# Causal and cross-attention masks added by 64 by 64 corners and by spare contraction rows, in a two-branch transformer kernel

**Profiler page.** The page is one execution under the profiler, slowest core; times in us unless marked ns, Lnnn a source line. Parts: engine busy times, 40 slices in busy tenths (PEclk is TensorE's granted clock), DMA queues, the critical chain, the costliest instruction groups (busy, mean ns, idle before and its releaser), DMA issues.

```text
span 863.4 us, 14508 instructions
## 1 busy us (share of the span) xinstructions
PE 739.5 (86%) x6032; PEld 342.8 (40%) x6034; DVE 524.6 (61%) x858; ACT 407.2 (47%) x547; POOL 60.8 (7%) x107
## 2 busy tenths in 40 slices
PE   4677899897788998977889998878899989899997
PEld 1424453333344433333444343334443325354443
DVE  4799943556969435579674355997734564742412
ACT  2107586452364864434657644255774536342200
POOL 4101100010110000110100001110000000000000
PEclk9759999999999999999999999999999999999999
DMA  3513311211130121211301303021022000000000
GB/s 105 166 31 121 131 41 47 63 53 50 53 95 30 43 70 37 80 35 45 92 30 44 101 4 103 12 80 38 32 69 62 20 25 17 1 1 0 1 12 12
DMA packets 30974, 44.26 MB, mean 51 GB/s; under 512 B 7076, under 2 KB 22948, under 8 KB 30654
## 3 DMA queue, kind: packets, MB, share of 16 engines
q1 hardware_dynamic: 26558, 31.91, 12.4%
q0 software_dynamic: 4352, 11.44, 4.3%
HBM read 12.48 MB, written 0.52 MB: 15 GB/s over the span
## 4 chain that ended last, share of the span: by engine, by line
PE 55%; DVE 27%; ACT 7%; issue 4%; DMA 4%; SPq 3%; POOL 0%; another core or an unknown queue 0%; ACTq 0%; DVEq 0%; POOLq 0%
DVE mx L1526 16%; PE wide L1077 11%; PE wide L1183 6%; PE wide L842 4%; ACT prob L1255 4%; PE wide L858 4%; PE wide L922 3%; PE wide L1191 3%; PE wide L923 3%; PE wide L1045 2%; PE wide L930 2%; PE wide L1013 2%; PE wide L1096 2%; DMA qstack<-part 2%; SPq L709 2%
## 5 line engine op out<-in xcount | busy, mean ns | idle before, releaser
L1526 DVE TENSOR_REDUCE mx<-wide 128x2 f32<-128x768 f32 (+4 forms) x240 | 234.5, 1031 | 87.4 <-PE wide L955 44.2
L1255 ACT ACTIVATE prob<-wide 128x1024 f32<-128x1024 f32 (+1 forms) x224 | 216.0, 1023 | 93.4 <-PE wide L1027 59.9
L949 PE MATMUL wide<-kstack,qstack 64*128 64x512 bf16 (+3 forms) x512 | 69.9, 329 | 27.7 <-DVE mx L1526 12.3
L1077 PE MATMUL wide<-prob,va 128*32 128x512 f32 (+3 forms) x1024 | 75.5, 435 | 10.7 <-ACT prob L1255 4.8
L1013 PE MATMUL wide<-qstack,kstack 64*128 64x384 bf16 (+3 forms) x512 | 64.0, 315 | 20.8 <-DVE mx L1526 19.1
L858 PE MATMUL wide<-ident_bf 128*128 128x512 bf16 x284 | 70.7, 388 | 5.0 <-issue 5.0
L1259 ACT ACTIVATE oa<-wide 128x512 f32<-128x512 f32 x64 | 38.4, 600 | 60.5 <-PE wide L1077 60.5
L955 PE MATMUL wide<-tri_q,ident_halves 64*128 64x128 bf16 (+2 forms) x704 | 62.8, 261 | 0.0
L1219 ACT ACTIVATE ra<-wide,eps 128x512 f32<-128x512 f32 x34 | 23.3, 684 | 72.7 <-PE wide L842 52.5
L1027 PE MATMUL wide<-tri_k,ident_halves 64*128 64x256 bf16 (+1 forms) x640 | 57.4, 259 | 0.0
L1183 PE MATMUL wide<-qstack,wv_t 128*128 128x512 f32 x128 | 56.0, 593 | 0.1
(11 more groups left out here) (198 smaller groups left out, 1000.5 us busy)
## 6 DMA issues: line engine op xcount, KB each, us to landing
qstack<-part SPq DMA_DIRECT2D x96, 128.0 KB
kstack<-part POOLq DMA_DIRECT2D x48, 128.0 KB, 2.7
od<-oa SPq DMA_DIRECT2D x16, 256.0 KB, 2.4
on<-oa POOLq DMA_DIRECT2D x16, 256.0 KB, 2.7
w<-in_w SPq DMA_DIRECT2D x4, 832.0 KB, 4.9
wv_t<-in_wv SPq DMA_DIRECT2D x1, 2048.0 KB, 10.6
w<-in_w SPq DMA_DIRECT2D x4, 320.0 KB, 2.8
w<-in_w SPq DMA_DIRECT2D x4, 256.0 KB, 3.5
```

The source lines that it names most:

```text
L949: pe.matmul(slot[:, o:o + keys], QST[b][r, i0 + k, t * P:(t + 1) * P], KST[b][r, i0 + k, 0:keys], start=(k == 0), stop=False, skip_group_c ...
L1077: mm = pe.matmul(W.at(u, l)[32 * j:32 * j + 32, kt * P:L], operand, probs, start=(kt == 0), stop=(kt == NT - 1 or s == "cvalues"))
L1255: nc.scalar.activation(PR[0:rows, E.buffer(piece, l), :], W.at(piece, l)[0:rows, :], ACT.Exp, scale=SCALE).then_inc(W.free(piece, l), 1)
L1526: v.tensor_reduce(MX[b][:, p, t, :, i:i + n], banks.rearrange("p a (h k) -> p a h k", k=k), AX.X, ALU.max).then_inc(W.free(piece, l), 1)
```

**Old kernel.**

| what | value |
|---|---|
| profiled execution, its own time | 865.19 us |
| its span | 863.4 us |
| PE busy | 739.5 us (86%), 6,032 matmuls |
| DVE busy | 524.6 us (61%) |
| ACT busy | 407.2 us (47%) |
| mean granted TensorE clock | 0.963 |
| 30 to 60 us: DVE busy, PE busy | 29.25 us, 18.05 us of 30 |
| 60 to 90 us: DVE busy, PE busy | 29.14 us, 24.36 us of 30 |
| 240 to 330 us: DVE, PE, ACT busy | 50.61, 78.72, 55.33 us of 90 |
| matmuls without use (L858) | 284, 70.7 us busy |

**Task.**

```python
i = jnp.arange(L)
causal_bias = jnp.where(i[None, :] <= i[:, None], 0.0, NEG)[None, None]     # NEG = -1e30
j = jnp.arange(S)                                                           # S = 77 keys
allowed = (j[None, None, :] <= seg_ids[:, :, None]) & (j[None, None, :] > seg_ids[:, :, None] - LOOKBACK)
cross_bias = jnp.where(allowed, 0.0, NEG)[:, None]

def sdpa(q, k, v, bias):                                                    # 16 heads of 8 channels
    scale = q.shape[-1] ** (-0.5)
    s = jnp.einsum('bhqd,bhkd->bhqk', q, k) * scale + bias
    p = jax.nn.softmax(s, axis=-1)
    return jnp.einsum('bhqk,bhkd->bhqd', p, v)

for l in range(N_LAYERS):
    ...
    o = merge_heads(sdpa(q, k, v, causal_bias)) @ Wo[l].T + bo[l]
    x = x + o
    ...
    oc = merge_heads(sdpa(qc, kc, vc, cross_bias)) @ Wo_c[l].T
    x = x + oc
    ...
    x = x + jax.nn.silu(h3 @ Wg[l].T) * (h3 @ Wu[l].T) @ Wd[l].T
```

**Patch.** The triangle of a causal block is now stored and added in 64 by 64 corners of its 128 by 128 block: four matmuls again, each with 64 contraction rows and 64 output partitions, on a quarter of the array, over 64 columns for each block where it was 128. The part of the block that no corner covers, and the cross mask of the last keys, goes into the contraction rows of the stacks that were zero: these rows are chosen by small matmuls at the start (`rows`), copied by ScalarE and stored into the stacks by DMA on SyncE (`spare_rows`, 16 partitions where `extra_rows` wrote 8). The cross mask of the first 64 keys is added by two matmuls where it was four; in the maxima the mask table is now the stationary side and 64 columns for each head are moved where it was 77. The mask of the last of the 77 keys enters through the row of maxima (`last_key_columns`). VectorE builds two mask tables instead of four. The pieces' lengths in the planner are lowered, PERIOD is 276.5 in place of 266.6, and every offset of SHIFT is a new number.

```diff
-PERIOD = 266.6
-BEHIND = 28.7
+PERIOD = 276.5
+BEHIND = 28.6
 PATIENCE = 0.2
 SHIFT = dict(
-    c2s=5.3, cscores0=18.0, cscores1=-1.3, csmax0=23.0, csmax1=-57.7, cvalues0=6.6, cvalues1=1.0, dense=32.3,
-    down=2.4, edown=-21.2, ffn=-4.2, fill=12.3, gate=-8.8, heads1=-3.7, heads2=-16.7, high0=13.4, high1=21.6,
-    high2=-7.8, kchigh=58.2, kclow=10.6, kvc=-0.6, late=11.2, low0=-28.0, low1=21.2, low2=12.1, masks=50.0,
-    mean=-3.6, moe=-10.4, mrow11=0.8, mrow20=7.8, mrow21=-18.0, nf=-9.1, norm1=-3.9, norm2=16.6, norm3=-149.9,
-    ocproj=18.4, oproj=-17.1, out=52.3, p1t=-1.7, p2t=-18.8, permute2=-28.7, qc=-6.3, rope0=10.5, rope1=-3.2,
-    router=-2.1, s1=-24.9, s2=-0.4, s2c0=-12.3, scores0=-2.4, small=34.4, smax0=1.2, spread=-16.9, vals=17.9,
-    values0=27.4, values1=4.1, var=-42.2, w1=12.4, w3=-19.5, xkc=3.5, xks=10.9, xqc=-18.5, xqs=11.2, xvc=9.9,
-    xvs=11.6)
+    c2s=-51.3, cscores0=31.0, cscores1=-6.4, csmax0=78.1, csmax1=0.8, cvalues0=-14.9, cvalues1=-13.6,
...
-        return n * (t + 3) * P / 2400 + 0.015, 2 * n * (t + 1) * P * 1.04e-3 + 0.065
+        return n * ((t + 1) * P + HALF) / 2400 + 0.015, 2 * n * (t + 1) * P * 1.04e-3 + 0.065
...
-            pe, dve = unit(t, k) if n == 1 else (0.41, 0.71)
+            pe, dve = unit(t, k) if n == 1 else (0.25, 0.71)
...
-                pe = (0.33 if v < 2 else 0.44) if n == 1 else 0.65
+                pe = (0.255 if v < 2 else 0.28) if n == 1 else 0.44
...
-        def extra_rows(eng, stack, src, landed):
-
-            eng.dma_start(stack[MROW:P:MSTEP, :, :], src).then_inc(landed, 16)
+        def spare_rows(eng, stack, r, src, landed):
+
+            if src.shape[0] == SPARE:
+                src = src.rearrange("x (o t) -> x o t", o=1).broadcast_to([SPARE, PAIRS, src.shape[1]])
+            eng.dma_start(stack[r:P:STEP, :, :], src).then_inc(landed, 16)
...
+            sp.wait_ge(s_zeros, N_ZEROS)
+            sp.wait_ge(s_copied, 2)
+            for b in range(B):
+                spare_rows(sp, KST[b], MROW, KROWS[:, :], s_rows)
+                spare_rows(sp, QST[b], MROW, FILL[:, :], q_landed[b])
...
-            for stack in KST:
-                extra_rows(sp, stack, ONES, s_ones)
-            extra_rows(sp, KCST, ONES[:, 0:B * S], s_ones)
+            sp.wait_ge(s_copied, 4)
+            for r in range(2):
+                spare_rows(sp, KCST, MROW + r, KCROWS[:, r, :], s_kcrows)
...
-                    extra_rows(sp, QST[b], FILL[:, :], q_landed[b])
+                    if l == 0 and at[0] == 2:
+                        sp.wait_ge(s_mask, N_MASK)
+                        spare_rows(sp, QST[b], MROW + 1, XROWS[SPARE:, b * L:(b + 1) * L], q_landed[b])
+                    rows = XROWS[0:SPARE, b * L:(b + 1) * L] if at[0] == 2 else FILL[:, :]
+                    spare_rows(sp, QST[b], MROW, rows, q_landed[b])
...
+            pe.wait_ge(s_choice, N_CHOICE)
+            for i in range(2):
+                u = ("rows", 0, i)
+                pe.wait_ge(W.free(u, 0), W.count(u, 0))
+                of = IDB[:, 0:S]
+                if i == 0:
+                    of = IDB[:, 0:STEP].rearrange("p (m o) -> p m o", o=1).broadcast_to([P, STEP, HALF])
+                for k in range(2):
+                    width = L if i == 0 else S
+                    mm = pe.matmul(W.at(u, 0)[0:SPARE, k * 512:k * 512 + width],
+                                   AROWS[:, 2 * i + k, :, :].rearrange("p a d -> p (a d)"), of, start=True, stop=True)
+                mm.then_inc(W.full(u, 0), 1)
...
+            def own(a):
+
+                return slice(a * HALF, (a + 1) * HALF)
+
+            def repeated(table, n):
+
+                return table.rearrange("r (o k) -> r o k", o=1).broadcast_to([HALF, n, HALF])
...
-                for half in range(2):
+                for c in range(2):
+                    rows, o = slice(c * HALF, (c + 1) * HALF), keys - P + c * HALF
                     for a in range(2):
                         r = slice(a * HALF, (a + 1) * HALF)
-                        bank = slot[:, a * 512:a * 512 + n * keys].rearrange("p (h k) -> p h k", k=keys)
-                        mm = pe.matmul(bank[:, :, keys - P:keys], IDH[r, half, :],
-                                       TRIQ[r, half:half + 1, :].broadcast_to([HALF, n, P]),
-                                       start=False, stop=(half == 1), skip_group_check=True)
+                        bank = slot[rows, a * 512:a * 512 + n * keys].rearrange("p (h k) -> p h k", k=keys)
+                        mm = pe.matmul(bank[:, :, o:o + HALF], IDB[r, own(a)], repeated(TRIQ[r, own(a)], n),
+                                       start=False, stop=True, skip_group_check=True)
...
-                for half in range(2):
-                    for a in range(2):
-                        r = slice(a * HALF, (a + 1) * HALF)
-                        mm = pe.matmul(slot[:, a * 512:a * 512 + n * S].rearrange("p (h k) -> p h k", k=S),
-                                       IDH[r, half, :],
-                                       CBQ[r, half, b * NT + t:b * NT + t + 1, :].broadcast_to([HALF, n, S]),
-                                       start=False, stop=(half == 1), skip_group_check=True)
+                for a in range(2):
+                    r = slice(a * HALF, (a + 1) * HALF)
+                    bank = slot[:, a * 512:a * 512 + n * S].rearrange("p (h k) -> p h k", k=S)
+                    mm = pe.matmul(bank[:, :, 0:HALF], CBK[r, b * L + t * P:b * L + (t + 1) * P],
+                                   repeated(IDB[r, own(a)], n), start=False, stop=True, skip_group_check=True)
...
-                apart = blocks[-1][2] if n > 1 else 512
-                for half in range(2):
+                apart = blocks[-1][2]
+                for c in range(2):
+                    rows = slice(c * HALF, (c + 1) * HALF)
                     for a in range(2):
                         r = slice(a * HALF, (a + 1) * HALF)
-                        bank = slot[:, a * 512:(a + 1) * 512]
-                        tri = TRIK[r, half, :]
+                        o = a * 512 + c * HALF
                         if n == 1:
-                            diagonal = bank[:, 0:P]
+                            diagonal, tri = slot[rows, o:o + HALF], TRIK[r, own(a)]
                         else:
-                            diagonal = bank[:, 0:apart + P].rearrange("p (h k) -> p h k", k=P)[:, ::apart // P, :]
-                            tri = TRIK[r, half:half + 1, :].broadcast_to([HALF, n, P])
-                        mm = pe.matmul(diagonal, IDH[r, half, :], tri, start=False, stop=(half == 1),
-                                       skip_group_check=True)
+                            diagonal = slot[rows, o:o + apart + HALF].rearrange("p (h k) -> p h k", k=HALF)
+                            diagonal, tri = diagonal[:, ::apart // HALF, :], repeated(TRIK[r, own(a)], n)
+                        mm = pe.matmul(diagonal, IDB[r, own(a)], tri, start=False, stop=True, skip_group_check=True)
...
-                for half in range(2):
-                    for a in range(2):
-                        r = slice(a * HALF, (a + 1) * HALF)
-                        mm = pe.matmul(slot[0:S, a * 512:(a + 1) * 512], IDH[r, half, 0:S],
-                                       CBK[r, half, b * L:(b + 1) * L], start=False, stop=(half == 1),
-                                       skip_group_check=True)
+                for a in range(2):
+                    r = slice(a * HALF, (a + 1) * HALF)
+                    mm = pe.matmul(slot[0:HALF, a * 512:(a + 1) * 512], IDB[r, own(a)], CBK[r, b * L:(b + 1) * L],
+                                   start=False, stop=True, skip_group_check=True)
...
+            for i in range(2):
+                u = ("rows", 0, i)
+                act.wait_ge(W.full(u, 0), W.count(u, 0))
+                for k in range(2):
+                    bank = W.at(u, 0)[0:SPARE, k * 512:(k + 1) * 512]
+                    if i == 0:
+                        ins = nc.scalar.activation((KROWS, FILL)[k][:, :], bank, ACT.Copy)
+                    else:
+                        ins = nc.scalar.activation(KCROWS[:, k, :].rearrange("p (b s) -> p b s", b=B),
+                                                   bank[:, 0:S].rearrange("p (o s) -> p o s", o=1).broadcast_to([SPARE, B, S]),
+                                                   ACT.Copy)
+                    ins.then_inc(s_copied, 1)
+                act.wait_ge(s_copied, 2 * i + 2)
+                act.sem_inc(W.free(u, 0), 1)
...
+            def choose_rows():
+
+                def step(ins):
+                    ins.then_inc(s_choice, 1)
+
+                def column(*at):
+                    return IDB[:, slice(*at)].rearrange("p (a d) -> p a d", a=1).broadcast_to([P, 2, len(range(*at))])
+
+                maxima, odd = slice(0, 2 * PARTS, 2), slice(1, STEP, 2)
+                keys, queries, cross, cross_all = (AROWS[:, i, :, :] for i in range(4))
```

(121 more changed lines are left out.)

67 lines of the change are left out of this document (27 added, 40 removed).

**Estimate beforehand.** TensorE was taken to bound the kernel where the change acts. Half of its some 61 us saving, less waits, is 31 us, and the start gives a net 2 us: 867.4 - 31 - 2, about 834 us, range 815 to 855.

**Effect.** New time over old: 1.0186, so slower.

The changed kernel took 884.38 us (median of 4 runs, 877.61 to 886.59) against 866.99 us for the kernel before: a ratio of 1.0186, 95% interval 1.0144 to 1.0228. It is slower by about 17 us, and the forecast was 834 us. The profiled execution was the fastest of the four, 877.61 us with a span of 875.3 us and a mean granted TensorE clock of 0.927 of full speed (0.903 to 0.914 in the other three); in the profiled execution before, of 865.19 us, it was 0.963.

The account below looks back on a forecast made before the run.

Parts of the forecast that it names:

- TensorE bounds the kernel where the masks are: Where the change acts, TensorE was said to carry 55% of the chain of waits, against 27% for VectorE.
- about half of what it saves comes out at the end: About half of TensorE's some 61 us should show, 31 us after waits; VectorE's reductions in the maxima hide the rest.
- the corners, at half the columns, save about 28 us of TensorE's time: Causal corners: 11 us on listed query-side matmuls, 13 us on key-side ones, about 4 us on shapes not listed.
- the forecast's own price for a column: Busy time of a causal key-side mask matmul, taken as about 44 ns plus 0.23 a column.
- two key-side cross mask matmuls in place of four save 19 us: Second cross mask (L1045): two matmuls in place of four save 19 us of TensorE's time.
- the query-side cross masks save 14 us: Cross mask at L980: 256 columns in place of 308 save 14 us of TensorE's time.
- the four corners of the array might work at the same time: Mask matmuls on TensorE: the saving would be perhaps 75 us, in place of some 61, if the corners overlap.
- the time saved could turn into waits: New order and wider row stores make each of four layers some 10 us longer: 876 us; slower by over 1%: 0.05.
- the 33 us forecast: Whole kernel: 31 us from TensorE's saving and a net 2 us at the start, off 867.4 us.
- the range: Whole kernel time of 815 to 855 us, around a forecast of 834 us.
- the sum had 61: TensorE's mask savings together, causal corners and both cross masks: some 61 us before half is taken.

**Why the prediction was wrong.**

The main cause is the shape of the stationary side. The change added its triangle corners, and the key-side cross mask, by matmuls with a 64 by 64 stationary side between score matmuls that have 64 by 128 (by 77 in the cross scores). At each pass from one shape to the other TensorE loses time, and the weight load behind the pass no longer runs ahead of its matmul (the corners' load starts 0.01 us before it, and 0.16 us with equal shapes). At full clock a unit (score matmuls and the mask matmuls behind them) of the maxima over 384 keys took 0.28 us before and 0.42 us after, though its mask matmuls had half the columns; a key-side cross unit took 0.64 us before and 0.67 us after, with half the mask matmuls. With the corners as they were and only their stationary side widened to 64 by 128, the units took 0.22 and 0.43 us, and the whole kernel 850.24 us in place of 884.38. With the 64 by 64 corners put alone into the kernel before, nothing else changed, it took 889.78 us where that kernel took 869.55.

The Trainium skill, "TensorEngine Tiling (Array Packing)", section Key Properties, says that changing the tiling mode drains TensorE. The runs agree: 0.20 us more for a 384-key unit with its two passes than for one without (0.42 against 0.22), 0.24 us more for a cross unit (0.67 against 0.43).

Point by point:

- That TensorE bounds the kernel where the masks are, and that about half of what it saves comes out at the end: right in the main. Between the profiled executions of the changed kernel and of the one with the wide corners TensorE was busy 68.8 us less and the time fell by 27.8 us (877.61 to 849.86), a factor of 0.40; the medians are 34.1 us apart.
- That the corners, at half the columns, save about 28 us of TensorE's time, priced by the busy time for a column of the old mask matmuls: this step failed. The price was read from matmuls of the same stationary shape as their neighbours, and it put the pass between shapes at nothing. The busy time of the corner groups did fall, from 120.3 to 85.2 us, and that of all mask groups from 185.4 to about 129 us. But the time from one unit to the next grew, and the score matmuls beside the corners with it: the query-side score group rose from 69.9 to 80.0 us busy, and TensorE as a whole from 739.5 to 771.6. (By the forecast's own price for a column the parts are about 7 us on the listed query-side matmuls, 15 on the key-side ones and 8 on the rest, where it had 11, 13 and 4; the sum hardly moves.)
- That two key-side cross mask matmuls in place of four save 19 us: failed for the same reason, as their stationary side went from 64 by 77 to 64 by 64, between scores of 64 by 77. In 64 units a step from 0.64 to 0.67 us is a loss of 2 us; with the wide side it is 0.43 us, a gain of 13.
- That the query-side cross masks save 14 us: right in kind, and less. Their shape stayed 64 by 128, the group fell from 27.0 to 17.1 us busy, and a unit from 0.42 to 0.26 us from start to start, which is 10 us in 64 units.
- That the four corners of the array might work at the same time: no gain of it shows. The 64 by 64 corners take 0.15 us from their start to the next score pair, the same corners with the wide side 0.06 us.
- That the time saved could turn into waits, by a new order that leaves TensorE waiting and by wider row stores, as the strongest way to a slower kernel: this was not the main cause. With the new order and the old masks the kernel took 867.70 us (ratio 1.0018, 0.9988 to 1.0049), and the new masks in the old order took 897.74 us, so the new order softens the loss. Waits of this kind did grow: TensorE's idle time before the self-attention maxima over 128 keys and before the cross maxima was 20.6 us before and 30.6 us after. But it was 27.5 us with the old masks in the new order, which cost no time, and 34.5 us with the wide corners, in 850.24 us.
- Even without the change of shape the gain is 19 of the 33 us forecast: 850.24 us, beside 869.55 us before in the same series. That is inside the range, but TensorE's busy time fell by 36.7 us (739.5 to 702.8) where the sum had 61. By the starts the two cross masks give 23 us in place of 33, the planner put in 25 more matmuls without use (70.7 to 76.3 us busy), and the granted clock was 0.951 for 0.963; these shares weren't separated by a run.

The clock takes part in the loss, and how much by itself stays open. With a granted clock of half or full, a mean of 0.927 over 875.3 us means 2 x 0.073 x 875.3 = 128 us at 1.2 GHz; before it is 64 us (0.963 of 863.4), with the wide corners 83 us (0.951 of 848.1). So the shape alone moved 45 us between the levels, which at half speed can be worth at most half of that, 22 of the 27.8 us between these two executions. An estimate from the executions of the changed kernel alone is lower: the one with a clock of 0.903 took 7.9 us longer than the one with 0.927, so the step from 0.927 to 0.951 would be worth about 8 us. The passes cost time without it too, as the units above are all at full clock. The low clock comes with the shape: 0.914 to 0.920 with the corners alone, 0.943 to 0.955 when only their stationary side was widened. A full-array matmul added to each unit of the maxima raised the clock of the changed kernel to 0.934 to 0.949 and left the time at 887.06 us.

**What to carry to other kernels.**

Small matmuls that alternate on TensorE should have the same stationary shape: before a stationary side is cut to 64 columns, look at its neighbours, and fill it with zero columns if they are wider (850.24 us in place of 884.38 here). A matmul's price is the distance between starts in the order in which it will run; the busy time of the mask groups fell by 30% here while a 384-key unit grew by half. When a saving is tested, one run with the old stationary shape and the new moving columns tells the two apart.

**What the runs showed of the hardware.**

A pass from a stationary shape of 64 by 128 (by 77 in the cross unit) to one of 64 by 64 and back cost 0.20 us in a 384-key unit, 0.14 us in a 256-key unit and 0.24 us in a cross unit, at full clock, against the same unit with one shape. At the lower level it was 0.21 us in a 384-key unit (0.63 us from 428.62 us in the changed kernel, 0.42 us from 366.75 us with the wide corners). The pass costs on both sides: from the score pair of 384 columns to its corners it took 0.27 us, and 0.17 us with the wide ones; from the corners to the next pair 0.15 us, and 0.06 us with the wide ones. A stationary side of 64 by 77 for the mask beside one of 64 by 77 for the scores showed no such cost (0.43 us for two pairs of 512 columns).

The clock stayed at its lower level over work that the profile shows as nearly gapless. In the changed kernel it fell behind 1.61 us without a matmul from 424.8 us on, and came back at about 440 us. Each line has a stretch, its length, the busy times of PE, PEld, DVE, ACT and POOL, and then the clock:

```profile
426.00:431.00 5.00, 4.46 (x48) 1.69 (x48) 3.86 (x4) 0.83 (x1) 0.00 (x0) 0.59 0.01 3
431.00:436.00 5.00, 4.77 (x40) 1.46 (x38) 4.95 (x6) 2.05 (x2) 0.00 (x0) 0.50 0.00 0
436.00:441.00 5.00, 5.00 (x46) 1.67 (x44) 3.50 (x7) 0.21 (x1) 0.00 (x0) 0.54 0.01 3
441.00:446.00 5.00, 4.88 (x78) 2.46 (x76) 3.49 (x3) 2.85 (x4) 0.00 (x0) 1.00 0.23 33
```

From 426 to 441 us TensorE ran self-attention scores with their corners, and value products that took 4.48 us where they take 2.36 at full clock. In the kernel before no low stretch behind 70 us was even a third as long. The passes are not the only thing that goes with one, though: the kernel with the wide corners has a low stretch as long, from about 365 to 379 us, in which TensorE waited more (busy 2.61 of 4 us from 366 to 370 us). The Trainium skill, "TensorE: Matmul & The Clock Gate", section What's actually happening, has the clock set by how busy the engine has been; the busy share of the profile does not foretell it here, with 4.46 to 5.00 of 5 us busy beside a clock of 0.50 to 0.59. What held the clock down wasn't isolated.
